# Layer 1 of a CIN recommender: three split products a chunk made plain fp32

## The edit

All seven products of a chunk are plain fp32 matmuls in the order of `k`. The rounding on ScalarE, the subtraction on VectorE, the split of W0 into parts and their semaphores are gone; two unused buffers keep the other buffers' addresses.

```diff
-SPLIT = [3, 4, 5]
-WHOLE = [k for k in range(KT) if k not in SPLIT]
...
-            def low_parts(t, c):
-
-                for i, k in enumerate(SPLIT):
-                    dve.wait_ge(s_z_high, len(SPLIT) * (CHUNKS * t + c) + i + 1)
-                    nc.vector.tensor_tensor(z_low[0:ROWS, c, k, :], pairs[0:ROWS, c, k, :],
-                                            z_high[:, i, :].bitcast(fp32), ALU.subtract).then_inc(s_z_low[c], 1)
...
-            def high_parts(t, c, first):
-
-                for i, k in enumerate(SPLIT):
-                    act.wait_ge(s_z[c], KT * t + k + 1)
-                    if i == 0 and c > 0:
-                        act.wait_ge(s_l1[c - 1], t + 1)
-                    elif i == 0 and not first:
-                        act.wait_ge(s_l1[CHUNKS - 1], t)
-                    nc.scalar.copy(z_high[:, i, :], pairs[0:ROWS, c, k, :]).then_inc(s_z_high, 1)
...
-            def layer1_whole(t, c, first):
+            def layer1(t, c, first):
 
                 s = c % 2
                 if not first or c >= 2:
                     pe.wait_ge(s_x1[s], before(t, c))
-                for k in WHOLE:
+                for k in range(KT):
                     rows = rows_of(k)
                     pe.wait_ge(s_z[c], KT * t + k + 1)
-                    nc.tensor.matmul(ps_x1[s][:, :], w0_sb[0:rows, k, :], pairs[0:rows, c, k, :],
-                                     start=k == WHOLE[0], stop=False)
-
-            def layer1_split(t, c):
-                out = ps_x1[c % 2][:, :]
-                for i, k in enumerate(SPLIT):
-                    pe.wait_ge(s_z_low[c], len(SPLIT) * t + i + 1)
-                    w_high, w_low = w0_high[:, i, :], w0_low[:, k, :]
-                    high, low = z_high[:, i, :], z_low[0:ROWS, c, k, :]
-                    nc.tensor.matmul(out, w_low, high, start=False, stop=False)
-                    nc.tensor.matmul(out, w_high, low, start=False, stop=False)
-                    last = nc.tensor.matmul(out, w_high, high, start=False, stop=k == SPLIT[-1])
+                    last = nc.tensor.matmul(ps_x1[s][:, :], w0_sb[0:rows, k, :], pairs[0:rows, c, k, :],
+                                            start=k == 0, stop=k == KT - 1)
                 last.then_inc(s_l1[c], 1)
-
-            def layer1(t, c, first):
-                layer1_whole(t, c, first)
-                layer1_split(t, c)
...
             def tile(t, first=False, last=False):
-                layer1_whole(t, 0, first)
+                layer1(t, 0, first)
                 if first:
                     pick(1, 1)
-                    pe.wait_ge(s_w0_sum, 2)
-                layer1_split(t, 0)
```

More of the change, by code:

```diff
@@ L100, in dlrm_tower @@
         pairs = sb("pairs", [128, CHUNKS, KT, COLS])
-        z_high = sb("z_high", [ROWS, len(SPLIT), COLS], fp32r)
-        z_low = sb_over("z_low", pairs_at, [128, CHUNKS, KT, COLS], fp32r)
+        room = sb("room", [128, 3 * COLS])
         x1 = sb("x1", [CIN, 2, CB, DIM])
@@ L106, in dlrm_tower @@
         x0_diag = sb("x0_diag", [128, 2, GROUPS, FIELDS + 1, GB])
-        w0_at = next_at()
         w0_sb = sb("w0_sb", [ROWS, KT, CIN])
-        w0_high = sb("w0_high", [ROWS, len(SPLIT), CIN], fp32r)
-        w0_low = sb_over("w0_low", w0_at, [ROWS, KT, CIN], fp32r)
+        more_room = sb("more_room", [128, 3 * CIN])
         g_at = next_at()
@@ L217, in dlrm_tower @@
         s_z = sems("s_z", CHUNKS)
-        s_z_high = sem("s_z_high")
-        s_z_low = sems("s_z_low", CHUNKS)
-        s_w0_high = sem("s_w0_high")
         s_l1 = sems("s_l1", CHUNKS)
@@ L449, in tile @@
                 if first:
-                    low_parts(t, 1)
                     products(t, 2, first)
-                    low_parts(t, 2)
                     diagonal(t, 0, first)
@@ L456, in tile @@
                 else:
-                    low_parts(t, 0)
                     products(t, 1, first, range(4, KT))
                     products(t, 2, first, range(5))
-                    low_parts(t, 1)
                     products(t, 2, first, range(5, KT))
                     diagonal(t, 0, first)
-                    low_parts(t, 2)
                     products(t, 3, first)
@@ L467, in tile @@
                 diagonal(t, 1, first)
-                low_parts(t, 3)
                 if not last:
@@ L479, in _ @@
             products(0, 0, True)
[L480 to L483, removed]
             products(0, 1, True, range(3))
@@ L589, in _ @@
             for j in range(H1T):
-                if j == 2:
-                    act.wait_ge(s_w0_sum, 1)
-                    nc.scalar.copy(w0_high[:, :, :], w0_sb[:, SPLIT[0]:SPLIT[-1] + 1, :]).then_inc(s_w0_high, 1)
                 act.wait_ge(s_ctx_mm, j + 1)
@@ L599, in tile @@
             def tile(t, first=False, last=False):
-                high_parts(t, 0, first)
-                high_parts(t, 1, first)
                 x1_copy(t, 0, first)
-                high_parts(t, 2, first)
                 x1_copy(t, 1, first)
@@ L613, in tile @@
                         periodic_copy(t + 1, q, False)
-                high_parts(t, 3, first)
                 x1_copy(t, 3, first)
```

## The program it belongs to

```
e  = stack([tbl_f[ids[:, f]] for f in range(39)], axis=1)        # 512 x 39 x 16
z  = einsum('bmd,bnd->bdmn', e, e).reshape(512, 16, 39 * 39)
X1 = einsum('bdp,po->bod', z, W0)                                # 128 maps
z  = einsum('bmd,bnd->bdmn', e, X1)
X2 = einsum('bdp,po->bod', z.reshape(512, 16, 39 * 128), W1)     # 128 maps
h  = concat([X1.sum(-1), X2.sum(-1), dense_ctx], axis=1)
h  = relu(h @ W_top1 + b_top1); h = relu(h @ W_top2 + b_top2); y = h @ W_top3
```

## Baseline

| what | value |
|---|---|
| median of 3 runs | 276.98 us (275.86 to 281.74) |
| the profiled execution | 276.05 us, its span 274.2 us |
| TensorE matmul busy | 226.4 us (83%) |
| VectorE busy | 184.3 us (67%) |
| ScalarE busy | 125.4 us (46%) |
| GpSimd busy | 131.9 us (48%), none of it after 172 us |
| share of the chain that ended last | GpSimd 46%, TensorE 24%, issue 14%, SyncE's queue 7% |

### Its profile

The page is one execution under the profiler, slowest core; times in us unless marked ns, Lnnn a source line. Parts: engine busy times, 40 slices in busy tenths (PEclk is TensorE's granted clock), DMA queues, the critical chain, the costliest instruction groups (busy, mean ns, idle before and its releaser), DMA issues.

```text
span 274.2 us, 3406 instructions
## 1 busy us (share of the span) xinstructions
PE 226.4 (83%) x1094; PEld 148.0 (54%) x1094; DVE 184.3 (67%) x279; ACT 125.4 (46%) x220; POOL 131.9 (48%) x122
## 2 busy tenths in 40 slices
PE   0019975699979985999898693799959999999996
PEld 0016572366847642676654462666536575478873
DVE  0798397899555887492778682259878640999270
ACT  1362250236473730647573163547404659992032
POOL 4778777889777777777777776000000000000000
PEclk9999997799997997799999799599999999999999
DMA  6960006776305667501776630047678940000000
GB/s 169 399 164 7 7 10 189 222 216 216 113 7 176 202 209 213 169 10 31 214 213 209 207 98 7 1 140 214 220 216 244 290 137 0 2 0 0 0 2 0
DMA packets 23572, 35.26 MB, mean 129 GB/s; under 512 B 5211, under 2 KB 9147, under 8 KB 23302
## 3 DMA queue, kind: packets, MB, share of 16 engines
q1 hardware_dynamic: 19782, 34.11, 39.9%
q0 software_dynamic: 3776, 0.97, 3.6%
HBM read 9.51 MB, written 0.00 MB: 35 GB/s over the span
## 4 chain that ended last, share of the span: by engine, by line
POOL 46%; PE 24%; issue 14%; SPq 7%; DMA 4%; ACT 2%; DVE 1%; DVEq 0%; ACTq 0%; POOLq 0%
POOL emb L321 46%; SPq L296 4%; PE bank L795 4%; PE bank L718 3%; PE bank L674 3%; SPq L287 3%; PE bank L801 2%; PE bank L802 2%; PE bank L800 2%; DMA emb<-tbl,ids_sb 2%; DMA pairs<-periodic 2%; ACT periodic L544 1%; PE bank L683 1%; DMA ids_sb<-ids 1%; PE bank L684 1%
## 5 line engine op out<-in xcount | busy, mean ns | idle before, releaser
L321 POOL DMA_INDIRECT emb<-tbl,ids_sb x118 | 131.7, 1116 | 38.4 <-issue 35.3
L369 DVE TENSOR_TENSOR pairs<-pairs,left 117x512 f32<-117x512 f32 x96 | 63.1, 691 | 15.0 <-DMA pairs<-periodic 14.6
L674 PE MATMUL bank<-pairs,w_sb 117*128 117x512 f32 (+1 forms) x128 | 61.5, 623 | 5.2 <-DVE pairs L369 5.2
L554 ACT CAST z_high<-pairs 117x512 fp32r<-117x512 f32 x48 | 26.8, 617 | 55.6 <-PE bank L685 41.1
L674 PEld LDWEIGHTS bank<-pairs,w_sb 117*128 117x128 f32 (+1 forms) x128 | 24.4, 197 | 31.6 <-issue 24.0
L375 DVE TENSOR_TENSOR z_low<-pairs,z_high 117x512 fp32r<-117x512 f32 x48 | 30.4, 687 | 12.1 <-ACT z_high L554 12.1
L718 PE MATMUL bank<-x_diag,x_t 128*128 128x320 f32 x128 | 37.7, 442 | 0.0
L683 PE MATMUL bank<-z_high,w_low 117*128 117x512 f32 x48 | 24.5, 511 | 12.1 <-DVE z_low L375 12.1
L386 DVE TENSOR_TENSOR x_diag<-bank,diag 128x1248 f32<-128x1248 f32 x16 | 23.2, 1452 | 12.1 <-PE bank L705 12.1
L575 ACT COPY g_sb<-bank 128x320 f32<-128x320 f32 (+1 forms) x64 | 27.3, 426 | 8.1 <-PE bank L718 1.4
L718 PEld LDWEIGHTS bank<-x_diag,x_t 128*128 128x128 f32 x128 | 23.3, 190 | 8.8
(11 more groups left out here) (72 smaller groups left out, 256.7 us busy)
## 6 DMA issues: line engine op xcount, KB each, us to landing
pairs<-periodic SPq DMA_DIRECT2D x80, 234.0 KB
left<-periodic SPq DMA_DIRECT2D x48, 78.0 KB
pairs<-periodic SPq DMA_DIRECT2D x16, 156.0 KB
emb<-tbl,ids_sb POOLq DMA_INDIRECT x118, 3.7
g_sb<-small_ids SPq DMA_DIRECT2D x1, 1216.0 KB, 6.7
pairs<-small_ids SPq DMA_DIRECT2D x1, 1216.0 KB, 12.6
pairs<-wt SPq DMA_DIRECT2D x2, 512.0 KB, 6.7
g_sb<-small_tables SPq DMA_DIRECT2D x1, 704.0 KB, 8.1
```

Of the source, the lines that this page charges most:

```text
L321: pool.indirect_dma_start(out=emb[:, t, f, :], out_offset=None, in_=tables[f], in_offset=bass.IndirectOffsetOnAxis(ap=ids_sb[:, t, f:f + 1 ...
L369: nc.vector.tensor_tensor(z, b, a, ALU.mult).then_inc(s_z[c], 1)
L554: nc.scalar.copy(z_high[:, i, :], pairs[0:ROWS, c, k, :]).then_inc(s_z_high, 1)
L674: nc.tensor.matmul(ps_x1[s][:, :], w0_sb[0:rows, k, :], pairs[0:rows, c, k, :], start=k == WHOLE[0], stop=False)
```

## Measured

Run time went down by 2.1%.

The changed kernel takes 271.34 us (median of 10 runs, 269.30 to 273.23) against 278.64 us for the kernel before in the same comparison (10 runs, 275.67 to 284.67): a ratio of 0.979 (95% interval 0.974 to 0.984), faster by about 2%. The ratio compares undisturbed executions alone and the medians take all of them, so the two need not agree exactly. The profiled execution took 271.9 us, its span is 270.1 us against 274.2. The runs also lie closer together: 4 us from lowest to highest instead of 9.

The account below looks back on a forecast made before the run. GpSimd's gathers were taken to bound the kernel up to about 172 us, TensorE from about 203 us to layer 1's end. The last tile's 2.1 us less two times 0.5 gained 1.1 us, giving 275.9 us (273.3 to 278.6).

Parts of the forecast that it names:

- No gather waits for layer 1, so the change doesn't move the point where they end.: GpSimd's gathers bound the kernel up to about 172 us; their last landing at 172.09 us was to stay unmoved.
- The work taken off VectorE beside the gathers is worth nothing there.: Up to about 172 us: most of 26.8 us of ScalarE rounding and 30.4 us of VectorE subtraction removed gains nothing.
- A plain product costs TensorE 0.17 us more than a split one, 0.5 us a chunk.: TensorE, layer 1: 0.86 us against 0.69 us; 8 us over 16 chunks, only 2 us of it behind the gathers.
- The last tile gains 1.1 us: one wait of 2.75 us goes, and longer products give back a part.: TensorE, last tile: chunk 1 ends 2.1 us earlier, at 203.5 us; chunks 2 and 3 give back 0.5 us each.
- The way to the other side, that TensorE's longer products delay the last tile, with 280 us.: Tiles before the last: TensorE's 6 us more use up idle time; with the last tile's 2 us, 280 us.

## Looking back

### Why the prediction was wrong

The time came out at 271.34 us against a forecast of 275.9 us (273.3 to 278.6), and at 0.979 of the time before where no change beyond 2% was held likely. The main cause of the gain that the traces show: the gathers on GpSimd, which bound the kernel until about 170 us, end earlier, because VectorE no longer runs the split's subtractions between its products. A gather that meets an instruction with two inputs in SBUF on VectorE can be held until a whole unbroken string of them is over, and it then ends 0.8 us behind the string. The kernel before had two holds of 4.80 and 5.11 us and one of 2.22; the longest one after the change is 2.87 us. In the two traces the last gather lands at 172.09 and 169.05 us: 3.0 of the 4.0 us by which layer 2 starts earlier, and just what the 118 gathers took less in all. The rest, 1.0 us, is the last tile's.

Over the timed runs the two parts are less certain. With the split left in the first three tiles alone the kernel took 275.38 us, with the split left in the last tile alone 276.32, and without any 271.34, against 278.21 with all of it: by these medians the first three tiles give 4.0 or 1.9 us, and the last one 2.8 or 5.0, according to which goes first.

- *No gather waits for layer 1, so the change doesn't move the point where they end.* This step failed, and the time with it. No semaphore ties a gather to VectorE, and that was taken for independence. Three subtractions put back into the changed kernel at each place of the split in the first three tiles, with outputs that nobody uses, brought the time to 291.71 us and the last landing to 188.77. The trace had shown it: gathers of 4.80 and 5.11 us among gathers of 0.94. The Trainium skill says it on the page "SBUF — State Buffer", section "Who interferes with whom": a VectorE instruction with two SBUF inputs contends with a GpSimd instruction that reads SBUF. By that rule each subtraction can hold a gather, which has its row numbers in SBUF; the traces agree. By the Trainium skill, same page, section "SBUF: two separate sides", whichever of the two starts first has the shared ports for the whole of its instruction, and the other is blocked. Here one gather was held longer than one instruction, 7.04 us over ten in a row, and the measurement decides.
- *The work taken off VectorE beside the gathers is worth nothing there.* The same failure. It is worth 3.0 us in the traces, and there are two ways in which it can act. Sums over one input, of about the same length and in the same places of the changed kernel, gave 279.67 us: 12 us less than the two-input subtractions, and 8 us more than none. The sums themselves let gathers through, but with them the seven products of a chunk ran unbroken in places and held a gather for 4.55 us; that their load made VectorE late, so that the replicas were all there, fits the trace and was not tested by itself. How the gain falls to these two ways was not separated.
- *A plain product costs TensorE 0.17 us more than a split one, 0.5 us a chunk.* Right: a plain chunk shows 6.01 us in the chain, a split one 5.49 (3.44 for the four plain blocks and 2.05 for the nine passes).
- *The last tile gains 1.1 us: one wait of 2.75 us goes, and longer products give back a part.* The mechanism was right, and in the two profiles the size too: 58.27 and 57.29 us from the landing to layer 2, a gain of 0.98. Over the runs the size isn't settled. By the medians the last tile gave 2.8 or 5.0 us, by the ratios of the times to the kernel before about 1.5; and with the split in the last tile alone one trace shows 60.99 us, with a wait of 3.57 us and 3 us at a granted clock of 0.50 (1.2 GHz) behind it; in the trace that the sum came from, the clock stood at 1.00 behind the wait of 2.75 us. The wait hung on transfers, as VectorE's order put chunk 1's subtractions behind products of chunk 2 that waited for replicas; with that order turned round, split and all, the last tile took 55.34 us, 2.0 less than with plain products.
- *The way to the other side, that TensorE's longer products delay the last tile, with 280 us.* This didn't come about: TensorE's wait ahead of the last tile grew from 6.01 to 11.83 us.
- The forecast also started from 276.98 us, the median of three runs; ten runs gave 278.64. A median of so few runs that spread over 6 us was a weak base.

### What to carry to other kernels

Look at the durations of the gathers on GpSimd before calling them independent: where one takes 5 us among others of 0.94, lay VectorE's timeline beside it and look for the gap at which it ends. Work taken off VectorE, instructions with two SBUF inputs above all, may then pay on GpSimd, and work put on it costs there, even where neither waits for the other by a semaphore. And in an in-order engine, see what stands ahead of the instruction that another engine waits for: moving one group of subtractions took 2.9 us out of the last tile's path in the trace, where taking out the whole split took 1.0.

### What the runs showed of the hardware that was not expected

- A hold need not be over with the instruction it began under. One gather was held across ten VectorE instructions (7.04 us), and tiny sums of 0.15 us between the subtractions let nothing through (5.66 us): they overlap both neighbours by 0.07 to 0.08 us. Sums of 0.6 us over one input did let it through, as did VectorE instructions that read PSUM. In most of the long holds the gather ended 0.81 to 0.83 us behind the end of the string, which with its 0.94 us puts the point where it is caught at about 0.12 us after its start, an estimate from these rows.
- Not every gather that starts during such a string is caught: in the kernel before those at 106.35, 107.59 and 108.84 us took 0.94 us while VectorE ran without a gap. It is mostly a matter of which comes first. Between 44 and 170 us of the eight traces, 121 gathers met a two-input instruction and still took 0.94 to 0.96 us, and 113 of them started at most 0.05 us behind that instruction; of the 207 that were caught, 184 started later than that. The wait can also fall to VectorE: its two-input instructions over 512 columns take 0.67 to 0.70 us, and the 84 that took 0.70 to 0.77 each had a gather that got through starting between 0.12 us before and 0.05 us behind their start.
- A caught gather isn't always held to the end of the string. Of eleven in the kernel before that had more such instructions close behind the one they met, eight were let through at that one's end and three at the end of the string. What decides this was not found. Such chance may be why the kernel before varies by 9 us from run to run and the changed one, with its shorter strings, by 4; only one run of each was traced, so this was not shown.
